# Adaptive-norm block on one core: one product for scores and hidden layer, a split expert table, value spread on ScalarE, and a deeper software pipeline

### What is the reference?

```python
x = x + attn(cond(x, w))               # modulated linear, LayerNorm, 16-head causal attention
x = x + ffn(cond2(x, w))               # cond2: linear, per-row 16x16 attention, linear
# cond2's attention, per row n:  heads attend to heads, 16 values each
scores = einsum('bnhd,bnjd->bnhj', kx, kx) / sqrt(16)
o      = einsum('bnhj,bnjd->bnhd', softmax(scores), kx)
# ffn, z = output of cond2, one row at a time
cluster_scores = z @ cluster_sigs.T                     # 8
tile_scores    = z @ sigs.T                             # 64
tile_idx = argmax in the best cluster, by calibrated gates
h    = gelu(z @ compress_w1 + compress_b1)              # 64, exact gelu
comp = tanh(h @ compress_w2 + compress_b2)              # 2
hh   = relu(comp @ spline_w1[tile_idx] + spline_b1[tile_idx])
mag  = hh @ spline_w2[tile_idx] + spline_b2[tile_idx]
y    = z + mag * directions[tile_idx] * output_scale
out  = LayerNorm(y) * gamma + beta
```

### Which lines change?

It does five things.

1. The 72 scores and the 64 hidden values of a tile come from one product with `z` as the stationary operand (2 x 136 columns); before, the scores were 2 x 72 columns and the hidden layer, transposed, 2 x 128. The hidden values of two tiles are then transposed together, the bias joins the gelu, and the second layer of both tiles is one product with a block-diagonal weight of four columns instead of two products.
2. The expert table is split into a high and a low part (`gath2`), and the gather is two float32r products of 322 columns.
3. The block-diagonal values `vbd` of the second attention are written by four ScalarE copies with a column scale, in place of one GpSimd product over 1024 columns.
4. The pipeline runs to tile i-11 in place of i-9, and the loop has 64+11 steps in place of 64+9.
5. The stages are listed in a new order on every engine.

```diff
-        hT = sb("hT", [CH + 1, 2, P])
+        hidn = sb("hidn", [P, 2, CH])
+        hT = sb("hT", [2 * CH, P])
...
+        gath2 = sb("gath2", [NT, 2, GATH + 1])
...
-            first, last = 12, T - 2
+            first, last = 14, T - 2
...
-            for i in range(last, T + 9):
+            for i in range(last, T + 11):
...
# TensorE
-                    for k in range(CK):
-                        mm(pb[:, C:C + NS], zT[:, k, :], wsc[:, k, 0:NS], ...)
-                    for k in range(CK):
-                        last = mm(pb[0:CH, C + P:C + 2 * P], wsc[:, k, NS:NS + CH], zT[:, k, :], ...)
+                    for k in range(CK):
+                        last = mm(pb[:, C:C + NS + CH], zT[:, k, :], wsc[:, k, :], ...)
...
-                    mm(pb[:, 0:GATH], ohT[:, :], gath[:, :], start=True, stop=True)
+                    for a in range(2):
+                        last = mm(pb[:, 0:GATH + 1], part(ohT[:, :]), part(gath2[:, a, :]), start=(a == 0), stop=(a == 1))
...
+                    if p == 1:
+                        nc.tensor.transpose(pb[:, C:C + P], hidn[:, :, :].rearrange("p u h -> p (u h)"), ident[:, :])
...
-                        for u in range(2):
-                            mm(pb[:, C + P + 2 * u:C + P + 2 * u + 2], hT[:, u, :], w2b[:, :], start=True, stop=True)
+                        mm(pb[:, C + P:C + P + 4], hT[:, :], w2b[:, :], start=True, stop=True)
...
# ScalarE
+                    for k in range(QG):
+                        last = fn(vbd[:, k, :], vm[:, 1 - p, :], ACT.Identity, bias=0.0, scale=pick4[:, k:k + 1])
+                    last.then_inc(S("spread"), 1)
...
# GpSimd
-                    g.tensor_tensor(vbd, bc(vm[:, 1 - p, :], 1, QG), bc(pick4[:, :], 2, G * DM), ALU.mult)
```

More of the change, by code:

```diff
@@ new lines, in step @@
+                if live(i, 8):
+                    wait(sp, "o2_out", t8, 64)
+                    sp.dma_start(on2[:, p, :], plain(odr, t8)).then_inc(D("on2_in", p), 16)
+                if live(i, 1):
+                    if live(i, 3):
+                        wait(sp, "xm_done", t3)
+                    sp.dma_start(xT[:, 1 - p, :, :], A["xT"][bass.ds(t1, 1), :, :, :].rearrange("o p k n -> (o p) k n"))\
+                        .then_inc(D("xT_in", 1 - p), 16)
+                if live(i, 6):
+                    wait(sp, "kxn_done", t6)
+                    sp.dma_start(plain(kxdr, t6), kxn[:, :]).then_inc(S("kx_out"), 16)
+                    sp.dma_start(plain(x1d, t6), x1[:, p, :]).then_inc(D("x1_out", p), 16)
+                    wait(sp, "kx_out", t6, 16)
+                    for u in range(2):
+                        sp.dma_start(vm[u * DH:(u + 1) * DH, p, :].rearrange("p (g d) -> p g d", d=DM),
+                                     kxdr[bass.ds(t6, 1), u * L:(u + 1) * L, :].rearrange(
+                                         "o (g k) (h d) -> (o k h) g d", k=QG, h=H)).then_inc(D("v2_in", p), 16)
@@ new lines, in step @@
+                if live(i, 11):
+                    wait(sp, "res_done", t11)
+                    sp.dma_start(plain(out_t, t11), res[:, 1 - p, :]).then_inc(D("out", 1 - p), 16)
+                if live(i, 10):
+                    wait_dma(sp, "x1_out", t10, p)
+                    sp.dma_start(xb[:, p, :], plain(x1d, t10)).then_inc(D("x1_back", p), 16)
+                if live(i, 5):
+                    if live(i, 7):
+                        wait_dma(sp, "x1_out", t7, 1 - p)
+                    sp.dma_start(x1[:, 1 - p, :], plain(x_t, t5)).then_inc(D("x_in", 1 - p), 16)
@@ L489, in step @@
-                if live(i, 5):
[L490 to L503, removed]
+                t1, t2, t3, t4, t5, t6, t7, t8, t9, t10 = (i - n for n in range(1, 11))
+                if live(i, 4):
+                    wait(pe, "pr_add", t4)
+                if live(i, 5):
                     for r in range(4):
                         mm(ps[:, 2, C:2 * C], oT[:, r, :], wout[:, r, :], start=(r == 0), stop=False)
+                if live(i, 1):
+                    wait(pe, "yT_done", t1)
+                    from_T(two(pa[:, 2, :], C), yTf).then_inc(S("y_nat"), 1)
@@ L515, in step @@
-                    last.then_inc(S("score_mm"), 1)
-                if live(i, 4):
+                    wait(pe, "o2_done", t7)
+                if live(i, 6):
+                    wait_dma(pe, "v2_in", t6, p, 2)
+                    for h in range(2):
+                        last = nc.tensor.transpose(pc[:, h * P:(h + 1) * P], vm[:, p, h * P:(h + 1) * P], ident[:, :])
+                    last.then_inc(S("mix_kT"), 1)
+                if live(i, 8):
+                    wait(pe, "zT_done", t8)
@@ L522, in step @@
                     last.then_inc(S("out_mm"), 1)
[L523 to L532, removed]
+                if live(i, 3):
+                    wait(pe, "qT0_done", t3)
+                    wait(pe, "kn_done", t3)
+                    four(pa[:, 0, :], kn, 0).then_inc(S("kT0_mm"), 1)
+                if live(i, 10):
+                    wait(pe, "gs_done", t10)
+                if live(i, 8):
+                    from_T(two(pb, 0), zT)
+                    for k in range(CK):
+                        last = mm(pb[:, C:C + NS + CH], zT[:, k, :], wsc[:, k, :],
+                                  start=(k == 0), stop=(k == CK - 1), skip_group_check=True)
+                    last.then_inc(S("score_mm"), 1)
+                if live(i, 6):
+                    wait(pe, "kT_done", t6)
+                    wait(pe, "mask_done", t6)
+                if live(i, 3):
+                    four(pa[:, 1, :], kn, 4).then_inc(S("kT1_mm"), 1)
+                if live(i, 6):
                     for g in range(G):
@@ L541, in step @@
                     last.then_inc(S("mix_scores"), 1)
-                if live(i, 4):
[L543 to L560, removed]
+                if live(i, 3):
+                    wait(pe, "kcat0_done", t3)
+                if live(i, 2):
+                    wait(pe, "xnT_parts", t2)
+                    project(pa[:, 0, :], lambda a, k: xnTs[:, p, a, k, :],
+                            lambda a, k: wq[:, a, k, 0 * 512:1 * 512]).then_inc(S("q0_mm"), 1)
+                if live(i, 5):
+                    wait(pe, "x1_done", t5)
+                if live(i, 4):
+                    wait(pe, "pn_done", t4)
+                    wait(pe, "pr_norm", t4)
                     for r in range(HP):
@@ L564, in step @@
                                         ident[:, :]).then_inc(S("pT_mm"), 1)
[L565 to L573, removed]
-                if live(i, 5):
-                    wait(pe, "sT_done", t5)
+                if live(i, 8):
+                    wait(pe, "scores_done", t8)
+                    wait(pe, "hidden", t8)
+                if live(i, 5):
+                    to_T(two(pb, 0), x1[:, 1 - p, :]).then_inc(S("x1T"), 1)
+                if live(i, 3):
+                    wait(pe, "kcat1_done", t3)
+                if live(i, 2):
+                    project(pa[:, 1, :], lambda a, k: xnTs[:, p, a, k, :],
+                            lambda a, k: wq[:, a, k, 1 * 512:2 * 512]).then_inc(S("q1_mm"), 1)
+                if live(i, 6):
+                    wait(pe, "sT_done", t6)
                     for q in range(QG):
@@ L596, in step @@
-                if live(i, 3):
+                if live(i, 5):
+                    wait(pe, "xm2_done", t5)
+                if live(i, 7):
+                    wait_dma(pe, "on2_in", t7, 1 - p)
+                    to_T(two(pb, 0), on2[:, 1 - p, :]).then_inc(S("omT"), 1)
+                if live(i, 4):
+                    wait(pe, "pT_done", t4)
+                if live(i, 1):
+                    wait(pe, "y_mv", t1)
+                    wait(pe, "xn_done", t1)
+                    to_T(two(pa[:, 2, :], 0), xn).then_inc(S("xnT_mm"), 1)
@@ new lines, in step @@
+                if live(i, 5):
+                    linear_T(two(pb, C), wk2, xm2).then_inc(S("kxT_mm"), 1)
+                if live(i, 2):
+                    wait(pe, "q1_raw", t2)
+                    wait(pe, "yT_low", t2)
+                    project(pa[:, 1, :], lambda a, k: y3f[:, p, a, k, 0:P],
+                            lambda a, k: wk[:, a, k, 1 * 512:2 * 512]).then_inc(S("k1_mm"), 1)
+                    wait(pe, "q0_raw", t2)
+                    project(pa[:, 0, :], lambda a, k: y3f[:, p, a, k, 0:P],
+                            lambda a, k: wk[:, a, k, 0 * 512:1 * 512]).then_inc(S("k0_mm"), 1)
@@ new lines, in step @@
+                if live(i, 4):
+                    wait(pe, "oT_done", t4)
+                if live(i, 5):
+                    wait(pe, "kxT_done", t5)
+                    from_T(two(pb, 0), kxT).then_inc(S("kxn_mm"), 1)
+                if live(i, 3):
+                    for r, t, s in HEADS:
+                        last = sim_tile(r, t, s)
+                    last.then_inc(S("sim_shared"), 1)
+                    wait(pe, "sim_shared", t3)
+                if live(i, 5):
+                    wait(pe, "kxn_done", t5)
```

(206 more changed lines are left out.)

465 lines of the change are left out of this document (152 added, 313 removed).

### Where does the old version spend its time?

How to read it: one execution, slowest core, us unless ns; L and a number is a source line. 1 busy time by engine, 2 the same in 40 slices (tenths; PEclk the granted TensorE clock), 3 DMA queues, 4 the chain that set the end, 5 groups by cost and what they waited for, 6 DMA issues and landing times.

```text
span 1919.0 us, 63488 instructions
## 1 busy us (share of the span) xinstructions
PE 1836.4 (96%) x25286; PEld 1489.1 (78%) x25286; DVE 1629.5 (85%) x4120; ACT 1237.6 (64%) x2514; POOL 1065.0 (56%) x775
## 2 busy tenths in 40 slices
PE   4899999999999999999999999999999999999974
PEld 3688888878888887887888888788888878878762
DVE  5577888888888899888889888888988988898765
ACT  2566676666667666666766666666666676666642
POOL 0455565565565566556556655655655565565522
PEclk7899999999999999999999999999999999999985
DMA  4011122122112112112211211221121121122121
GB/s 145 9 26 37 41 46 46 40 42 44 39 44 44 37 42 44 44 38 46 42 38 44 44 44 38 41 45 40 44 44 39 40 44 44 38 47 43 44 48 28
DMA packets 337972, 83.09 MB, mean 43 GB/s; under 512 B 277007, under 2 KB 336879, under 8 KB 337903
## 3 DMA queue, kind: packets, MB, share of 16 engines
q1 hardware_dynamic: 337902, 82.12, 19.6%
HBM read 48.51 MB, written 33.55 MB: 43 GB/s over the span
## 4 chain that ended last, share of the span: by engine, by line
PE 93%; DVE 4%; POOL 1%; ACT 1%; issue 1%; SPq 0%; DMA 0%; POOLq 0%; ACTq 0%; DVEq 0%
PE pa L439 29%; PE ps L518 6%; PE pa L446 6%; PE pb L418 6%; PE ps L505 6%; PE ps L469 5%; PE ps L476 4%; PE pc L652 3%; PE pc L538 3%; PE pa L418 3%; PE ps L562 3%; PE pb L425 3%; PE pb L610 3%; PE pb L513 2%; PE ps L520 2%; PE pb L430 2%
## 5 line engine op out<-in xcount | busy, mean ns | idle before, releaser
L1106 POOL TENSOR_TENSOR yve<-ymv,eps 128x1 f32<-128x1 f32 x64 | 12.1, 190 | 547.3 <-DVE ymv L1007 547.3
L439 PE MATMUL pa<-wq,xnTs 128*128 128x512 f32 x768 | 213.4, 414 | 0.0
L439 PE MATMUL pa<-wv,y 128*128 128x512 f32 x768 | 210.4, 410 | 1.9 <-ACT kn L782 0.3
L439 PE MATMUL pa<-wk,y 128*128 128x512 f32 x768 | 211.8, 411 | 0.0
L1098 POOL TENSOR_TENSOR rn<-nrg,mhalf 128x16 f32<-128x16 f32 x64 | 203.4, 3177 | 4.2 <-DVE nrg L1055 3.7
L1086 POOL TENSOR_TENSOR rn<-nrg,mhalf 128x16 f32<-128x16 f32 x64 | 186.6, 2915 | 17.7 <-DVE nrg L1033 11.6
L439 PEld LDWEIGHTS pa<-wv,y 128*128 128x128 f32 x768 | 134.8, 188 | 32.3 <-issue 5.4
L1091 POOL TENSOR_TENSOR bd<-vm,pick 128x1024 f32<-128x1024 f32 x64 | 121.9, 1905 | 65.3 <-PE pc L652 61.5
L439 PEld LDWEIGHTS pa<-wq,xnTs 128*128 128x128 f32 x768 | 137.4, 192 | 24.9 <-ACT kcat L736 0.3
L439 PEld LDWEIGHTS pa<-wk,y 128*128 128x128 f32 x768 | 134.7, 188 | 27.8
L1103 POOL TENSOR_TENSOR pr<-pr,rden 128x1056 f32<-128x1056 f32 x64 | 135.9, 2123 | 2.9 <-DVE rden L927 2.9
(11 more groups left out here) (222 smaller groups left out, 5206.1 us busy)
## 6 DMA issues: line engine op xcount, KB each, us to landing
xT<-in_xT SPq DMA_DIRECT2D x64, 128.0 KB, 2.4
x<-in_x SPq DMA_DIRECT2D x64, 128.0 KB, 2.1
x1d<-x SPq DMA_DIRECT2D x64, 128.0 KB, 1.7
kxdr<-kxn SPq DMA_DIRECT2D x64, 128.0 KB, 1.7
vm<-kxdr SPq DMA_DIRECT2D x128, 64.0 KB, 2.8
odr<-o SPq DMA_DIRECT2D x256, 32.0 KB, 2.0
on<-odr SPq DMA_DIRECT2D x64, 128.0 KB, 2.1
xb<-x1d SPq DMA_DIRECT2D x64, 128.0 KB, 2.1
```

The source lines that it names most:

```text
L439: last = mm(bank, part(lhs(a_, k)), part(rhs(b_, k)), start=(n == 0), stop=(n == 3 * CK - 1))
```

### How fast was the old version?

| | |
|---|---|
| median of three runs | 1917.88 us (1917.01 to 1918.57) |
| the profiled execution, its own time | 1920.77 us |
| its span in the trace | 1919.0 us |
| busy PE / DVE / ACT / POOL | 1836.4 / 1629.5 / 1237.6 / 1065.0 us (96 / 85 / 64 / 56%) |
| chain that ended last | PE 93%, DVE 4%, POOL 1%, ACT 1% |
| small product of the hidden layer, L594, whole span | 17.6 us in 128 records |
| transposes of the one-hot matrix, L595, whole span | 19.4 us in 64 records |
| spread of the values on POOL, L1091, whole span | 121.9 us, 64 of 1905 ns |

### Did it help?

The edit saved 1.2% of the run time.

The changed kernel takes 1895.51 us (median of four runs, 1894.26 to 1897.32), the kernel before 1918.22 us beside it: a ratio of 0.9882, 95% interval 0.9868 to 0.9896. That is 22.7 us faster, less than half of the 49 us that were forecast; the time itself lies inside the range of 1842 to 1900 us. The profiled execution took 1894.26 us, with a span of 1892.4 us. Against the profiled execution before (1920.77 us) that is 26.5 us; what follows compares these two traces, so it explains some 4 us more than the medians differ by.

What follows compares the result with a forecast made beforehand. TensorE was taken to bound the kernel: 1918 us less 59 (0.92 us a tile over 64 tiles) plus 12 for the ends gave 1871, taken as 1869 us for slight VectorE relief; range 1842 to 1900 us.

Steps and rivals of the forecast that it cites:

- TensorE sets the step, and what leaves its stream leaves the step: Mid-kernel, TensorE is busy 577.5 of 580 us; work removed shortens the 27.7 us step unless another engine becomes the limit.
- The gather loses 0.40 us a tile: Expert-table gather on TensorE: 0.80 us a tile falls to 0.35 to 0.45 us with two float32r products, saving 0.40 us.
- Scores and hidden layer lose 0.52 us: Scores and hidden layer on TensorE: 1.21 us a tile becomes one product of 0.69 us, saving 0.52 us.
- The hidden transpose and the second layer: On TensorE, one transpose per two tiles comes in and one small product goes out, about even.
- Two more steps cost some 12 us at the ends: Pipeline fill and drain: two more thin steps add some 12 us at the two ends.
- The new orders leave several microseconds between each producer and TensorE's use, and the shorter GpSimd queue relieves VectorE: Engine orders: several microseconds of slack before each TensorE use; slight VectorE relief takes the forecast from 1871 to 1869 us.
- the move of the spread to ScalarE: Value spread: four copies add 1.8 us a step to ScalarE, which has 9 us free; GpSimd loses 1.9; neither on path.
- Rival, VectorE's in-order waits hold TensorE for over 2 us in every step: End-of-step softmax and clamp in VectorE's row hold TensorE over 2 us a step, giving 1940 us; slower had chance 0.09.

### Why was the prediction right in direction and wrong in size?

The main cause of the outcome: TensorE's stream got shorter by 0.86 us a tile, 55 us over 64 tiles, as a ledger of block starts in the two traces shows, and about half of that was given back, 18.4 us at the two ends of the deeper pipeline and 12 us in a new wait of TensorE on VectorE in every second step. What was left is a span of 1892.4 in place of 1919.0 us, and a time of 1895.5 in place of 1918.2 us. The forecast had 59 us less for the stream, 12 us more for the ends, nothing for waits, and 2 us less for a relieved VectorE.

- *TensorE sets the step, and what leaves its stream leaves the step.* Right. With the split gather alone the kernel took 1900.3 us, 17.6 us less; the gather's block had shrunk by 0.25 us, 16 us over 64 tiles.
- *The gather loses 0.40 us a tile.* Mis-sized, 10 us too much. It loses 0.25 us (0.735 to 0.487). The old cost was read from busy time over a rounded count of tiles (16.1 us over 20, 0.80 us), and the new one, two float32r products of 322 columns, is 0.49 us and not 0.35 to 0.45.
- *Scores and hidden layer lose 0.52 us.* Mis-sized the other way, by some 5 us: 1.07 us fell to 0.47, so 0.61 us goes (unrounded averages). The hidden transpose and the second layer came out even, as said.
- *Two more steps cost some 12 us at the ends.* Right in kind, too small: the span less 64 steps grew from 119.3 to 137.7 us. TensorE idles 8.8 us more in the first 180 us and 10.2 us more from 1740 us on. With all new operations but the old orders and depth, these ends were 112.0 us, so orders and depth together cost 25.7 us there; no run parts the two. This term and the wait below are the two that ate the gain.
- *The new orders leave several microseconds between each producer and TensorE's use, and the shorter GpSimd queue relieves VectorE.* This step failed. It was read from the order of the listing, with durations of the old trace; but durations depend on what runs beside them. In the new order a 16-column VectorE instruction meets GpSimd's product over 1056 columns and lasts 1.92 in place of 0.24 us, and in every second step a table load of 1.28 us delays the exponential. Where both meet, VectorE's row has no room left: TensorE waits 0.38 us every second step, 12 us in all. VectorE was relieved in sum (busy 1592.4 in place of 1629.5 us; two other small instructions, of about 1 us each before, took 0.17 us after), but not in the part of its row that TensorE waits for. With the value spread put back on GpSimd behind that product, a second small instruction was held for 1.8 us and the kernel took 2011.7 us. So with GpSimd's product at that place, the only one tried, the new orders turn the gain into a loss; the prediction had priced the move of the spread to ScalarE at nothing.
- *Rival, VectorE's in-order waits hold TensorE for over 2 us in every step.* The mechanism was right, its size 0.19 us a step. With the spread on GpSimd the step grew by 2.08 us, part of it through a clock that fell behind the longer waits (0.58 on average over 4 us behind a wait of 2.1 us). The price put on the rival doesn't add up: 2 us in each of 64 steps on top of 1918 us, less 59 and plus 12 us, is about 2000 us and not 1940.
- *The new orders themselves* don't carry the gain. All new operations in the old orders and depth took 1894.3 us, the same as the changed kernel: 0.39 us a step longer, 25.7 us shorter at the ends. With the spread left on GpSimd the old orders took 1883.1 us, 12 us under the changed kernel. So the spread on ScalarE costs the old orders 11 us.

### What carries over to other kernels?

Price a block on a dense engine by the starts of its neighbours in the timeline and not by its busy time, and give a reordered row of VectorE no credit for slack until it is known which of its small instructions will fall beside a long GpSimd one. A held instruction costs nothing where the row behind it has room, and can be found in the trace before the change by a duration far above that of its like. A deeper software pipeline has to win its fill and drain back: here new orders and depth together saved 0.39 us a step, which over 64 tiles only just paid for 25.7 us at the ends. When a run comes out far off and stops at the loop's turn, look at the instruction queue's packets before blaming the change.

### What did the hardware show that was not expected?

- A loop that had run without fetching began to fetch its instructions at every turn after a small edit that made its body shorter: nine packets of 16.4 KB and a stop of 4.5 us at each of 24 jumps. Writing out two more steps ahead of the loop took the kernel from 2035.1 to 1883.1 us.
- Behind such a stop the granted clock was 0.50 for 3 us (1.2 GHz, the lower level) and 0.70 on average over the next 3.3 us; before it TensorE had been idle for 4.5 us. Six products took 2.92 us where they take 1.66 at full clock, so the stop costs more than its own length.
- A VectorE instruction over 16 columns took 1.92 us instead of 0.24 (means); the one looked at ended 0.03 us after the GpSimd product that had started 0.02 us ahead of it.
